# The last layer norm's scaling on ScalarE, and the experts' first loads issued in the router's stage

**Trace summary.** How to read it: one execution, slowest core, us unless ns; L and a number is a source line. 1 busy time by engine, 2 the same in 40 slices (tenths; PEclk the granted TensorE clock), 3 DMA queues, 4 the chain that set the end, 5 groups by cost and what they waited for, 6 DMA issues and landing times. The chain is left out here.

```text
span 1304.3 us, 21061 instructions
## 1 busy us (share of the span) xinstructions
PE 1120.4 (86%) x6335; PEld 655.3 (50%) x6374; DVE 833.7 (64%) x1555; ACT 624.9 (48%) x1304; POOL 588.3 (45%) x582
## 2 busy tenths in 40 slices
PE   5489989999999985898897986997999998999965
PEld 2152222222222223455753555355898876888753
DVE  6399989999999945665464557897233333222246
ACT  1126767777777782455213342221455554444360
POOL 7000346667346363677441101266544367555411
PEclk8899999999999997899999888998999999999988
DMA  4990244134130004000000002001898888888786
GB/s 136 157 221 14 56 47 61 28 42 61 27 43 13 13 9 170 1 1 1 1 3 1 2 1 73 26 1 45 239 245 247 231 243 246 253 262 262 241 262 223
DMA packets 128382, 137.19 MB, mean 105 GB/s; under 512 B 47430, under 2 KB 99366, under 8 KB 128207
## 3 DMA queue, kind: packets, MB, share of 16 engines
q1 hardware_dynamic: 118783, 110.42, 34.7%
q0 software_dynamic: 9216, 25.18, 6.0%
q10 hardware_dynamic: 272, 0.26, 0.1%
HBM read 109.06 MB, written 24.12 MB: 102 GB/s over the span
## 5 line engine op out<-in xcount | busy, mean ns | idle before, releaser
L495 ACT ACTIVATE l_ret_store<-attn_st 128x512 f32<-128x512 f32 x512 | 280.0, 598 | 106.0 <-PE attn_st L406 89.9
L519 DVE TENSOR_REDUCE attn_neg<-attn_mx 128x8 f32<-128x1024 f32 x256 | 298.9, 1201 | 14.6 <-PE attn_mx L386 13.7
L2002 DVE SCALAR_TENSOR_TENSOR exp_sums<-exp_y_ps,moe_mask,exp_sums 128x256 f32 x159 | 76.9, 483 | 210.5 <-PE exp_y_ps L1916 103.5
L1907 PE MATMUL exp_h_ps<-keep_prod,exp_w 128*88 128x128 f32 x1272 | 170.9, 278 | 10.7 <-DMA keep_prod<-in_w 5.3
L386 PE MATMUL attn_mx<-attn_k_st,attn_q_st 96*128 96x512 bf16 x512 | 155.3, 385 | 18.0 <-DVE attn_neg L519 15.3
L406 PE MATMUL attn_st<-attn_q_st,attn_k_st 128*128 128x512 bf16 x473 | 160.3, 383 | 6.2 <-DMA attn_q_st<-attn_neg_rows 3.2
L1907 PEld LDWEIGHTS exp_h_ps<-keep_prod,exp_w 128*88 128x88 f32 x1272 | 147.1, 158 | 29.7 <-DMA exp_w<-in_w 13.9
L418 PE MATMUL attn_o<-l_ret_store,l_ret_tab 128*32 128x512 f32 x1024 | 137.1, 607 | 2.8 <-ACT l_ret_store L495 0.8
L1867 POOL DMA_INDIRECT y_rows<-exp_sums,moe_dst_i x96 | 93.8, 977 | 83.8 <-DVE exp_sums L2002 75.9
L1862 POOL DMA_INDIRECT exp_rows<-x_rows,moe_tok_i x96 | 91.6, 954 | 81.6 <-PE exp_xt_ps L1896 62.6
L406 PEld LDWEIGHTS attn_st<-attn_q_st,attn_k_st 128*128 128x128 bf16 x512 | 48.2, 97 | 159.3 <-ACT l_ret_store L495 115.6
(11 more groups left out here) (310 smaller groups left out, 1870.3 us busy)
## 6 DMA issues: line engine op xcount, KB each, us to landing
exp_w<-in_w SPq DMA_DIRECT2D x254, 176.0 KB
keep_prod<-in_w SPq DMA_DIRECT2D x64, 176.0 KB
exp_tiles<-y_rows SPq DMA_DIRECT2D x11, 768.0 KB, 10.4
parts<-l0b_front SPq DMA_DIRECT2D x32, 192.0 KB, 10.7
attn_k_st<-parts SPq DMA_DIRECT2D x48, 128.0 KB, 7.2
attn_q_st<-parts SPq DMA_DIRECT2D x48, 128.0 KB, 7.9
l_ret_tab<-in_tables SPq DMA_DIRECT2D x4, 1024.0 KB, 10.6
exp_sums<-y_rows SPq DMA_DIRECT2D x5, 768.0 KB, 10.4
```

The lines of the kernel that those rows point to most:

```text
L495: act.activation(probs[s % 2][:, h], st_ps[n % BANKS][:], ACT.Exp, scale=SCALE0).then_inc(exp_done, 1)
L519: dve.tensor_reduce(neg[m % 2][:, i], mx_ps[slot["score", n] % 2][:].rearrange("p (j k) -> p j k", k=P), AX.X, ALU.max, negate=True).then_ ...
L1907: mm = pe.matmul(h_ps[b % 2][0:HALF, j * P:(j + 1) * P], w1[n][:, k, j], xt[b % XB][:, 0, k], start=(k == 0), stop=(k == KT - 1))
L2002: dve.scalar_tensor_tensor(out=sums[:, bass.ds(at, 1)], in0=y_ps[b % 2][:, 0:E].unsqueeze(1), scalar=mask[:, b:b + 1], in1=sums[:, bass.ds ...
```

**Starting point.**

| what | before |
| --- | --- |
| time, median of 3 runs (lowest to highest) | 1298.42 us (1297.67 to 1303.19) |
| profiled execution: its time, its span | 1306.32 us, 1304.3 us |
| busy PE / DVE / ACT / POOL | 1120.4 / 833.7 / 624.9 / 588.3 us |
| one gather (L1862, POOL), x96 | 954 ns mean |
| one scatter (L1867, POOL), x96 | 977 ns mean |
| one step's `up` (L1907, PE, 8 matmuls), `down` (L1916, 4 matmuls) | 278 ns, 379 to 383 ns mean each matmul |
| a tile's first terms (L2011, DVE), scaling of a tile (L2026, DVE) | 473 ns, 407 ns mean |
| statistics of a tile (L2019, L2021, DVE), power (L1884, POOL) | 427 and 182 ns, 1039 ns mean |

**Reference program.**

```
x = layernorm(x + attention(x)); x = layernorm(x + int8_ffn(x)); x = layernorm(x + retention(x))
probs = softmax(x @ gate_w.T)                       # 64 experts
topk_w, topk_idx = top_k(probs, 6); topk_w /= sum(topk_w)
h = silu(einsum('th,eih->tei', x, experts_w1))      # 256 -> 176
y = einsum('tei,ehi->teh', h, experts_w2)           # 176 -> 256
routed = sum over the 6 chosen experts of topk_w * y
shared = (silu(g) * u) @ shared_down.T              # g, u = split(x @ shared_gate_up.T)
out = layernorm(x + routed + shared)
```

**Modification.** Three things change. The scaling of the last norm moves from VectorE, (x - mean) * rstd, to ScalarE, x * rstd + shift, with VectorE computing shift = -mean * rstd for a group at a time. The first six gathers and the loads of the first five steps' weights are issued at the end of GpSimd's and SyncE's programs in `route`. For that, the buffers of weights, rows and hidden values and their semaphores are made in `moe`, the first two row buffers lie in `spare` in place of the hidden values', the zeroing of hidden values and w2 moves from VectorE in `experts` to GpSimd in `route`, and the mask is computed after `tok_i` and not before it. 12 of the 64 diagonal matrices of the read back, not 16, lie in the row buffers.

```diff
@@ -1460,6 +1460,7 @@
 STEPS = FULL + EXPERTS - 1
 TILES = STEPS + 1
 RING = 70
+B, RB, LEAD = 5, 9, 6
 TAKEN = range(TOP - 4, TOP)
 NORM = ((0, 4), (4, 8), (8, 12), (12, 15), (15, 16))
 Y_ROWS = TOP * TOK
@@ -1556,6 +1557,13 @@
             sp.wait_ge(owner_out, 16)
             sp.dma_start(owner[:], a["owners"].rearrange("(o n) -> o n", o=1)).then_inc(owner_in, 16)
             sp.wait_ge(owner_in, 16)
+            sp.wait_ge(keep["padded"], 2 + B)
+            for b in range(B):
+                e = sp.value_load(owner[0:1, b:b + 1], min_val=0, max_val=EXPERTS - 1)
+                sp.dma_start(keep["w1"][b][:], a["w1"][e].rearrange("p (k j n) -> p k j n", k=KT, j=2)
+                             ).then_inc(keep["w_in"][b], 16)
+                sp.dma_start(keep["w2"][b][0:HALF], a["w2"][e].rearrange("p (j n) -> p j n", j=2)
+                             ).then_inc(keep["w_in"][b], 16)
             sp.wait_ge(x_out, 16)
 
         @block.gpsimd
@@ -1591,6 +1599,8 @@
             ordered(pool.affine_select(out=below[:, 1], in_=below[:, 1], compare_op=ALU.is_ge, fill=0.0,
                                        base=0, pattern=[[1, EXPERTS]], channel_multiplier=-1))
             ordered(pool.memset(sums[:, 0], 0.0))
+            for m in keep["ht"] + keep["w2"]:
+                pool.memset(m[:], 0.0).then_inc(keep["padded"], 1)
             for n in range(UNITS):
                 width = SH_TILES[n % ST]
                 pool.wait_ge(silu, n + 1)
@@ -1603,6 +1613,11 @@
                     pool.wait_ge(hot_used, n - HOTS + 1)
                 pool.tensor_scalar(hot_low[:, n % HOTS], iota[:, 0:P], low[:, t, k:k + 1], None,
                                    ALU.is_equal).then_inc(hot_low_in, 1)
+            pool.wait_ge(x_out, 16)
+            pool.wait_ge(tok_in, 1)
+            for t in range(LEAD):
+                pool.indirect_dma_start(keep["rows"][t], None, a["x_rows"], bass.IndirectOffsetOnAxis(
+                    ap=tok_i[:, t:t + 1], axis=0)).then_inc(keep["rows_in"][t], 16)
 
         @block.tensor
         def _(pe):
@@ -1769,17 +1784,17 @@
                     dve.tensor_scalar(hot_low[:, n % HOTS], iota[:, 0:P], low[:, t, k:k + 1], None, ALU.is_equal)
                 dve.tensor_scalar(hot_high[:, n % HOTS], iota[:, 0:FULL], high[:, t, k:k + 1], token[:, t:t + 1],
                                   ALU.is_equal, ALU.mult).then_inc(hot_in, 1)
-            dve.wait_ge(bounded, 1)
-            low_end, high_end = (b_ps[:, j * TILES:(j + 1) * TILES].rearrange("p (i q) -> p q i", i=2) for j in range(2))
-            chain(dve.tensor_scalar(above[:].rearrange("p (q i) -> p q i", i=2), low_end, lane[:, 0:1], None, ALU.is_le))
-            dve.scalar_tensor_tensor(out=mask[:].rearrange("p (q i) -> p q i", i=2), in0=high_end, scalar=lane[:, 0:1],
-                                     in1=above[:].rearrange("p (q i) -> p q i", i=2), op0=ALU.is_gt, op1=ALU.mult)
             dve.wait_ge(hot_used, len(pairs))
             most = m_ps[:, 0:(TOP - 1) * FULL].rearrange("p (k j) -> p k j", k=TOP - 1)
             last = t_ps[:, 2 * P:2 * P + FULL]
             chain(dve.tensor_reduce(first_k[:], most.rearrange("p k j -> p j k"), AX.X, ALU.add))
             chain(dve.scalar_tensor_tensor(out=tok_f[:], in0=first_k[:], scalar=-1.0, in1=last, op0=ALU.add, op1=ALU.add))
             dve.tensor_copy(tok_i[:], tok_f[:]).then_inc(tok_in, 1)
+            dve.wait_ge(bounded, 1)
+            low_end, high_end = (b_ps[:, j * TILES:(j + 1) * TILES].rearrange("p (i q) -> p q i", i=2) for j in range(2))
+            chain(dve.tensor_scalar(above[:].rearrange("p (q i) -> p q i", i=2), low_end, lane[:, 0:1], None, ALU.is_le))
+            dve.scalar_tensor_tensor(out=mask[:].rearrange("p (q i) -> p q i", i=2), in0=high_end, scalar=lane[:, 0:1],
+                                     in1=above[:].rearrange("p (q i) -> p q i", i=2), op0=ALU.is_gt, op1=ALU.mult)
             chain(dve.scalar_tensor_tensor(out=k_at[:, 0:TOP - 1], in0=most, scalar=0.0,
                                            in1=k_rows[:].unsqueeze(2).to_broadcast([P, TOP - 1, FULL]),
                                            op0=ALU.is_gt, op1=ALU.mult))
@@ -1795,16 +1810,12 @@
         sb, ps, sem = scope(nc, ctx, "exp")
         tok_i, dst_i, mask, owner, ident = (keep[n] for n in ("tok_i", "dst_i", "mask", "owner", "ident"))
         x, x_t, weight = keep["x"], keep["x_t"], keep["weight"]
-        B, RB, YB, XB, LEAD = 5, 9, 8, 2, 6
-        w1 = [sb(f"w1_{i}", [P, KT, 2, HALF]) for i in range(B)]
+        YB, XB = 8, 2
+        w1, w2, rows_all, rows, ht = (keep[n] for n in ("w1", "w2", "rows_all", "rows", "ht"))
+        w_in, rows_in, padded = (keep[n] for n in ("w_in", "rows_in", "padded"))
+        tiles = sb("tiles", [P, RING, KT, P])
         spare = keep["spare"]
-        w2 = [spare[0:HPAD, (2 + i) * 2 * E:(3 + i) * 2 * E].rearrange("p (j n) -> p j n", j=2) for i in range(2)] + [
-            sb(f"w2_{i}", [HPAD, 2, E])[:] for i in range(2, B)]
-        rows_all = sb("rows", [P, RB * E])
-        rows = [rows_all[:, i * E:(i + 1) * E] for i in range(RB)]
-        tiles = sb("tiles", [P, RING, KT, P])
         xt = [spare[:, i * E:(i + 1) * E].rearrange("p (o k t) -> p o k t", o=1, k=KT) for i in range(XB)]
-        ht = [spare[0:HPAD, (2 + i) * E:(3 + i) * E].rearrange("p (j t) -> p j t", j=2) for i in range(2)]
         sums = sb("sums", [P, RING, E])
         LOW = RING // TOP
         flat = tiles[:].rearrange("p r k n -> p (r k n)")
@@ -1812,7 +1823,7 @@
                 sums[:].rearrange("p r n -> p (r n)")[:, (t - LOW) * TOP * E:(t - LOW + 1) * TOP * E]
                 ).rearrange("p (k n) -> p k n", k=TOP) for t in range(NT)]
         over = sums[:].rearrange("p r n -> p (r n)")[:, (NT - LOW) * TOP * E:]
-        EARLY = RB * E // P // len(TAKEN) * len(TAKEN)
+        EARLY = (RB - 2) * E // P // len(TAKEN) * len(TAKEN)
         diag = [rows_all[:, i * P:(i + 1) * P] for i in range(EARLY)] + [
             over[:, i * P:(i + 1) * P] for i in range(len(TAKEN) * NT - EARLY)]
         cleared = sem("cleared")
@@ -1822,24 +1833,20 @@
         s_ps = xt_ps + h_ps
         diag_in, weighed = sem("diag_in"), sem("weighed")
         norm = norm_parts((sb, ps, lambda n: sem("ln_" + n)), keep, turn=False)
-        added, stored = sem("added"), sem("stored")
+        added, stored, shift_in = sem("added"), sem("stored"), sem("shift_in")
+        shift = sb("shift", [P, NT])
         got_in = [sem(f"got_in{t}") for t in range(NT)]
-        w_in = [sem(f"w_in{i}") for i in range(B)]
-        rows_in = [sem(f"rows_in{i}") for i in range(RB)]
         y_out = [sem(f"y_out{i}") for i in range(YB)]
-        padded = sem("padded")
         turned, tile_in, xt_in, h_made, h_in, y_made, y_in = (sem(n) for n in (
             "turned", "tile_in", "xt_in", "h_made", "h_in", "y_made", "y_in"))
         block = ctx.enter_context(nc.Block())
 
         @block.sync
         def _(sp):
-            sp.wait_ge(padded, 2 + B)
-            for b in range(STEPS):
+            for b in range(B, STEPS):
                 n = b % B
                 e = sp.value_load(owner[0:1, b:b + 1], min_val=0, max_val=EXPERTS - 1)
-                if b >= B:
-                    sp.wait_ge(y_made, b - B + 1)
+                sp.wait_ge(y_made, b - B + 1)
                 sp.dma_start(w1[n][:], a["w1"][e].rearrange("p (k j n) -> p k j n", k=KT, j=2)).then_inc(w_in[n], 16)
                 sp.dma_start(w2[n][0:HALF], a["w2"][e].rearrange("p (j n) -> p j n", j=2)).then_inc(w_in[n], 16)
             for n in range(B):
@@ -1867,8 +1874,6 @@
                 pool.indirect_dma_start(a["y_rows"], bass.IndirectOffsetOnAxis(ap=dst_i[:, t:t + 1], axis=0),
                                         sums[:, t % RING], None).then_inc(y_out[t % YB], 16)
 
-            for t in range(LEAD):
-                gather(t)
             for b in range(STEPS):
                 if b + LEAD < FULL:
                     gather(b + LEAD)
@@ -1979,11 +1984,14 @@
                         act.wait_ge(y_out[m], 16 * len(range(m, FULL, YB)))
                 t, k = n // len(TAKEN), TAKEN[n % len(TAKEN)]
                 act.activation(diag[n], ident[:], ACT.Copy, scale=weight[:, t, k:k + 1]).then_inc(diag_in, 1)
+            for n, (a0, a1) in enumerate(NORM):
+                act.wait_ge(shift_in, n + 1)
+                for t in range(a0, a1):
+                    act.activation(x[:, t], x[:, t], ACT.Identity, scale=norm["rstd"][:, t:t + 1],
+                                   bias=shift[:, t:t + 1]).then_inc(norm["normed"], 1)
 
         @block.vector
         def _(dve):
-            for m in ht + w2:
-                dve.memset(m[:], 0.0).then_inc(padded, 1)
             def clear(t):
                 if t >= RING:
                     dve.wait_ge(y_out[(t - RING) % YB], 16 * ((t - RING) // YB + 1))
@@ -2020,22 +2028,22 @@
                 dve.wait_ge(norm["stat"], t + 1)
```

(23 more changed lines are left out.)

**Effect.** The kernel needs nearly the same time, 0.49% less.

| | before | after |
| --- | --- | --- |
| time, median of 7 runs (lowest to highest) | 1298.86 us (1297.08 to 1303.19) | 1293.11 us (1289.08 to 1297.30) |
| ratio to before, 95% interval | | 0.9951 (0.9929 to 0.9973) |
| profiled execution, its span | 1306.32 us, 1304.3 us | 1297.30 us, 1295.6 us |

What follows compares the result with a forecast made beforehand. The prediction took the kernel as a long chain, with TensorE full (39.84 of 40 us) behind the experts' start, changed at two seams: 1298.4 - 4 - 2.7, or 1291.7 us, range 1287.5 to 1296.5.

Steps and rivals of the forecast that it cites:

- 4 us off at the start: Router-to-experts handover: first `up` 2.4 us earlier and following steps about 2 us more, estimated at 4 us.
- 2.7 at the end: After the last tile is summed: VectorE without scaling keeps up with TensorE, ScalarE pass ends near 1293.3, 2.7 us earlier.
- The barrier opens 3 us later: Start of experts' stage: six gathers on GpSimd end near 905.6, so the barrier opens some 3 us later, near 906.6.
- The first `up` 2.4 us earlier: Start of experts' stage: first `up` near 908.9 instead of 911.30, its rows and weights in place before the barrier.
- the forecast of 2.3 us: From barrier opening near 906.6 through a turn and two copies to the first `up` near 908.9.
- The next steps gain about 2 us more: Steps after the first: no waiting for first weights, TensorE sooner at full clock, about 2 us gained.
- An earlier start is not eaten by a transfer limit: Experts' stage behind the start: TensorE busy 39.84 of 40 us, so an earlier start should shift the whole stage.

**Why the prediction came out right, and where its reasons were wrong.**

**The main cause.** The kernel became faster (1298.86 to 1293.11 us, ratio 0.9951, 0.9929 to 0.9973) for two separate reasons. Times here are counted from the token list (`tok_i`), and steps from 0. First, the weights of the first five steps are in place when the experts' stage opens: at step 10 the three kernels with early weights stood 38.9 us after the token list, and the three that asked for them after the barrier 42.2 to 43.6. With the weights put back, and the gathers left early, the kernel took 1296.58 us, ratio 0.9983 (0.9966 to 1.0000); with the gathers put back, and the weights left early, 1291.52 us, ratio 0.9951 (0.9931 to 0.9970). How much of this the zeroing of their buffers brings, which moved out of the stage too, no run separates. Second, VectorE no longer falls behind TensorE at the end: it adds the last sum 0.24 us after TensorE instead of 2.94, and the stretch from the last scatter to the end shrinks from 58.30 to 55.21 us.

**The sum and the time.** The prediction took 4 us off at the start and 2.7 at the end, for 1291.7 us. The traces show 4.17 and 3.09. The measured median is 1.4 us above the forecast. Both terms had nearly the right size, but in each of them errors cancelled, and that was luck.

**The barrier opens 3 us later: too little.** The prediction let the barrier open about 1 us after the last of the six gathers was issued. It opened 6.0 us later than before (11.67 for 5.71). The step that failed is that an issued gather is a finished one for GpSimd. The drain, the instruction that ends GpSimd's program in the router's stage, took 7.28 us and ended 2.1 us after the last gather's record; with the gathers moved back, or before the change, it ended with GpSimd's arithmetic, ahead of the token list. That the drain waits for the data to land is inferred: in the kernel before, the first turn that waited for rows came 1.9 us after the end of their gather's record (905.15 to 907.05).

**The first `up` 2.4 us earlier: wrong.** It came 13.94 us after the token list, against 13.77. From the barrier to the first `up` the forecast of 2.3 us was right (907.71 to 909.98), but the later barrier took back all that the weights in place had given.

**The next steps gain about 2 us more: the mechanism was right, the size was off.** From the first `up` to step 7 they gained 4.6 us. Both reasons given are in the traces: TensorE, which stood idle for 2.57 us of that stretch before, didn't wait at all after, and its clock was granted at 0.50 (the 1.2 GHz level) for 4.11 us from the first `up` where before it was so for 6.95 us; for the same 124 matmuls it was busy 2.01 us less, how much of it by the clock alone no run separates. That made up for the missing 2.4 us, and so the term of 4 us came out.

**An earlier start is not eaten by a transfer limit: doubtful just behind the start.** The prediction read it off a stretch 50 us later, in which TensorE was busy for 39.84 of 40 us. With the gathers moved back the stage ran 1.45 us further ahead of the changed kernel at step 7 and nothing at step 10, where it waited for weights that took 6.25 us to come. Transfers moved 256 to 259 GB/s there, while steps at full pace ask for 251 and GpSimd fetched rows ahead of need. That the flow of transfers took the lead back is likely but inferred, since other stretches reach 267 GB/s. In the stretch that the prediction read, a TensorE that is full and transfers at 245 GB/s stood side by side; only the first was read. Most of the changed kernel's lead was not eaten: it was 4.4 us at step 7, 2 to 4 us through the stage and 4.17 at the last scatter, but two traces of the same program in this stage (before, and the scaling alone) differ by up to 2.4 us along the way.

**The end, 2.7 us: the reason was right, the size came together from other parts.** Without the scaling VectorE keeps TensorE's pace of 2.26 us a tile, and its lag of 2.94 us shrinks to 0.24. The handover over GpSimd, VectorE and ScalarE costs more than was forecast: from the last addition to the end of the scaling 3.26 us, where the prediction had 2.7 and VectorE alone had needed 2.57. So from TensorE's last sum to the end of the scaling 2.0 us are gained (5.51 to 3.50), not 2.7. Some 0.8 us more came between the end of the scaling and the end of the program (8.3 to 7.5 us), which was not forecast and whose cause stays open. With the scaling alone changed the stretch from the last scatter took 54.77 us and the kernel 1295.84 us, ratio 0.9985 (0.9964 to 1.0007); with it alone put back, 58.17 us and 1296.94 us, ratio 0.9982 (0.9963 to 1.0001).

**What stays open.** In the whole time each half alone is at the edge of what the runs can tell: by the ratios they save 0.15% and 0.18%, and the whole change 0.49%. So the shares of 4 and 3 us rest on one trace of each kernel, though on six that agree. And the first cause is not divided further. Before, VectorE's zeroing of the weight buffers held back SyncE's first request until 4.30 us after VectorE's first work behind the barrier; with the zeroing in the router's stage and the weights asked for behind the barrier it came after 0.88 us. What moving the zeroing alone would have brought, without any early load, no run shows.

**What to carry to other kernels.**

Loads that a stage needs first can be issued in the stage before, but a drain at the stage's end may hold the barrier for them. Here SyncE's loads were issued by 853.5 us, over 40 us ahead of the token list, and its drain right behind them took 0.06 us; six gathers of GpSimd, which had to wait for the token list, held the barrier for all engines 6 us longer. Look first at what holds the loads back after the barrier: here it was 3.3 us of zeroing on another engine. An earlier first product is not yet a gain: with the gathers moved back it came 1.2 us sooner, and by step 10 nothing was left of it, because a later load was not there. Work that is off the busiest engine's pace by little (on VectorE, scaling included, 9.62 us between the variances of two groups of four tiles, 2.41 a tile, for 2.26 on TensorE) shows only at the end, as a lag, and is best moved to an engine that is idle there.

**What was not expected of the hardware.**

A drain at the end of GpSimd's program lasted until about 2 us after the last gather's record (7.28, 7.25 and 7.23 us in the three traces with gathers ahead of it), but ended within 0.1 us of the last arithmetic where there were none. The bare issue of a gather, 0.95 us, hides this.

The same code takes different times far from any change: VectorE's first instruction in the router's stage started at 807.43 us in the trace of the kernel before and at 801.51 us with the scaling alone changed, with identical code ahead of it. A difference of two spans, 8.7 us here, has to be split at a common instruction before it is put down to a change.
